# Layer norm statistics, the bias of layer 2 and the closing matmuls of a four-layer graph network

## The diff under test

In the handover the sum of squares and the mean come from bn_stats and bn_aggr on VectorE, one pair per tile. ScalarE takes one Sqrt per chunk and norm and VectorE a reciprocal. All five divisions stand ahead of the loop, the bias of layer 2 is added by GpSimd, and both weight products stand ahead of the loop on ScalarE. In the streams of layers 0, 1 and 3 the closing matmuls are gone: every matmul has stop=True, and VectorE waits for the joining matmul. The core of the diff:

```diff
-                                    rows[:, s % RING, row0[k]:row0[k] + AW], start=True, stop=False)
+                                    rows[:, s % RING, row0[k]:row0[k] + AW], start=True, stop=True, skip_group_check=True)
...
-            def closing(group):
-                for k in range(NC):
-                    ins = pe.matmul(pp[:, group % BANKS, k, 0:1], zeros[:, :], zeros[:, 0:1], start=False, stop=True)
-                ins.then_inc(S["closed"].sem, 1)
...
+    def gathered_by(c, k):
+        s0, m = chunks[c]
+        if k == m // 2:
+            return s0 + m
+        return s0 + min(2 * k + 3, m - 1)
...
-                dve.wait_ge(S["closed"].sem, S["closed"].at(group + 1))
+                dve.wait_ge(S["slot_sums"].sem, S["slot_sums"].at(gathered_by(c, k)))
...
-                link(dve.tensor_reduce(total[:, 0, ts], xres[:, ts, :], X, ALU.add))
-                link(dve.tensor_scalar(nmean[:, 0, ts], total[:, 0, ts], -1.0 / CH, None, ALU.mult))
+            def moments(i, r):
+                for t in range(i * CHUNK, (i + 1) * CHUNK):
+                    ins = dve.bn_stats(halves[:, r, t, :], (hres if r else xres)[:, t, :])
+                link(ins)
+                for t in range(i * CHUNK, (i + 1) * CHUNK):
+                    ins = dve.bn_aggr(both[:, r, t, :], halves[:, r, t, :])
+                link(ins)
+                link(dve.tensor_scalar(var[:, r, parts[i]], both[:, r, parts[i], 1], EPS, None, ALU.add))
...
-                dve.wait_ge(S["roots"].sem, S["roots"].at(2 * NORMS * i + 2 * r + 2))
-                link(dve.tensor_tensor(shift[:, r, ts], nmean[:, r, ts], rstd[:, r, ts], ALU.mult))
+                dve.wait_ge(S["roots"].sem, S["roots"].at(rooted[i, r]))
+                link(dve.reciprocal(rstd[:, r, ts], std[:, r, ts]))
+                link(dve.scalar_tensor_tensor(shift[:, r, ts], both[:, r, ts, 0], -1.0, rstd[:, r, ts], ALU.mult, ALU.mult))
...
             dve.wait_ge(S["zeroed"].sem, S["zeroed"].at(2))
+            for i in range(CHUNKS):
+                divide(i)
             finish(0)
+            deviation(0, 0)
+            finish(1)
+            if NORMS == 2:
+                moments_again(0)
             for i in range(CHUNKS):
+                at = i * CHUNK
+                if i + 1 < CHUNKS:
+                    deviation(i + 1, 0)
                 if NORMS == 2:
                     deviation(i, 1)
+                for t in range(max(at - 2, 0), at):
+                    evacuate(t)
+                if i + 2 < CHUNKS:
+                    finish(i + 2)
+                if NORMS == 2 and i + 1 < CHUNKS:
+                    moments_again(i + 1)
+                for t in range(at, at + 3):
+                    evacuate(t)
...
+            if n == 2:
+                pool.wait_ge(S["bias"].sem, S["bias"].at(16))
+                for i, ts in enumerate(parts):
+                    pool.wait_ge(S["steps"].sem, S["steps"].at(mark["divided", i]))
+                    z = sums[:, ts, :, 0:C]
+                    pool.tensor_tensor(z, z, bias[:, :].rearrange("p (h c) -> p h c", h=H).unsqueeze(1).to_broadcast([P, CHUNK, H, C]),
+                                       ALU.add).then_inc(S["biased"].sem, 1)
...
-                    ins = act.activation(sq[:, r, j, :], (hres if r else xres)[:, t, :], ACT.Square, bias=nmean[:, r, t:t + 1],
-                                         accum_out=ss[:, r, t:t + 1])
...
-                act.activation(var[:, r, ts], var[:, r, ts], ACT.Ln).then_inc(S["roots"].sem, 1)
-                act.wait_ge(S["roots"].sem, S["roots"].at(done + 1))
-                act.activation(rstd[:, r, ts], var[:, r, ts], ACT.Exp, scale=-0.5).then_inc(S["roots"].sem, 1)
+                act.activation(std[:, r, parts[i]], var[:, r, parts[i]], ACT.Sqrt).then_inc(S["roots"].sem, 1)
...
+            root(0, 0)
+            if NORMS == 2:
+                relus(0)
+            for k in range(NC):
+                weights(k)
             for i in range(CHUNKS):
+                if i + 1 < CHUNKS:
+                    root(i + 1, 0)
                 if NORMS == 2:
+                    root(i, 1)
+                    if i + 1 < CHUNKS:
+                        relus(i + 1)
+                for t in range(at, at + 5):
                     step(t)
```

More of the change, by code:

```diff
@@ L1540, in stream_edges @@
              "carry_read", "rescale", "shifted", "exps", "exps_back", "probs", "last_tops", "lasts", "chain",
-             "messages", "messages_too", "slot_sums", "closed", "added", "row_gate")
+             "messages", "messages_too", "slot_sums", "added", "row_gate")
     S = {name: sig("stream_" + name) for name in names}
@@ L1606, in stream_edges @@
         chosen = room("e_chosen", [P, 2, FOLDS, FS])
-        zeros = sb("m_zeros", [P, P], BF16, c2) if PAIRS else None
         line = sb("e_line", [P, 2, HALF * P], BF16, c2)
@@ L1793, in joining @@
                     ins = pe.matmul(pp[:, bass.ds(at, 1), k, 0:AW].rearrange("p a f -> p (a f)"), oh[:, s // 4 % 3, s % 4, :],
-                                    rows[:, s % RING, row0[k]:row0[k] + AW], start=False, stop=False)
+                                    rows[:, s % RING, row0[k]:row0[k] + AW], start=False, stop=True, skip_group_check=True)
                 ins.then_inc(S["slot_sums"].sem, 1)
-            def closing(group):
-                for k in range(NC):
-                    ins = pe.matmul(pp[:, group % BANKS, k, 0:1], zeros[:, :], zeros[:, 0:1], start=False, stop=True)
-                ins.then_inc(S["closed"].sem, 1)
             turns = (turn_scores, turn_ends, turn_carry, turn_back)
@@ L1818, in _ @@
                             joining(s0 + 4 * i - 1, group, before)
-                            closing(group - 1)
                     else:
@@ L1829, in _ @@
                         joining(s0 + 4 * i + 1, group + 1, middle)
-                        closing(group)
                         if i == m // 4 - 1:
-                            closing(group + 1)
                             opening(s0 + m - 1, group + 2)
-                            closing(group + 2)
                     else:
@@ L1890, in link @@
                 dve.wait_ge(S["chain"].sem, S["chain"].at(steps[0]))
-            if PAIRS:
-                dve.memset(zeros[:, :], 0.0)
             link(dve.memset(end[:, :, :], 0.0))
@@ L2116, in stream_edges @@
                       messages_too=SLOTS if NC == 2 else NG * len(BY_ACT), slot_sums=SLOTS,
-                      closed=SLOTS // 2 + NCH if PAIRS else 0, added=(SLOTS // 2 + NCH if PAIRS else SLOTS) + (NCH - 1) * NC, row_gate=NG - RB)
+                      added=(SLOTS // 2 + NCH if PAIRS else SLOTS) + (NCH - 1) * NC, row_gate=NG - RB)
         counts["own_summed"] = SLOTS // HALF if HALVES else NCH
@@ L2221, in handover @@
     ROWS = 4
-    names = ("steps", "top_turned", "top_exps", "weights", "zeroed", "weights_turned", "weights_copied", "squared", "relued", "squared_again",
+    names = ("steps", "top_turned", "top_exps", "weights", "zeroed", "weights_turned", "weights_copied", "relued", "biased",
              "roots", "added", "saved", "staged", "turned", "copied", "product", "evacuated", "bias")
     shared = dict(staged="tile_staged", turned="tile_turned", copied="tile_copied", product="tile_product", evacuated="tile_evacuated",
-                  squared="norm_squared", weights="weights_loaded", weights_turned="weights_turned", weights_copied="weights_copied",
+                  biased="norm_squared", weights="weights_loaded", weights_turned="weights_turned", weights_copied="weights_copied",
                   zeroed="weights_zeroed", bias="finish_loaded", steps="finish_steps", roots="norm_roots")
@@ L2230, in handover @@
     parts = [slice(t, t + CHUNK) for t in range(0, T, CHUNK)]
+    order = [(0, 0)]
+    for i in range(CHUNKS):
+        order += [(i + 1, 0)] if i + 1 < CHUNKS else []
+        order += [(i, 1)] if NORMS == 2 else []
+    rooted = {key: k + 1 for k, key in enumerate(order)}
     mark = {}
@@ L2242, in handover @@
         gb = sb("n_gb", [P, 2, 2], F32, c)
-        total, nmean, ss, var, rstd, shift = [sb("n_" + name, [P, NORMS, T], F32, c) for name in ("total", "nmean", "ss", "var", "rstd", "shift")]
-        sq = sb("n_sq", [P, 2, CHUNK, CH], F32, c)
+        halves = sb("n_halves", [P, NORMS, T, 6], F32, c)
+        both = sb("n_both", [P, NORMS, T, 2], F32, c)
+        var, std, rstd, shift = [sb("n_" + name, [P, NORMS, T], F32, c) for name in ("var", "std", "rstd", "shift")]
         hres = sb("n_hres", [P, T, CH], F32, c) if m == 3 else None
@@ L2255, in handover @@
         pt, pb = pw[0:H, 0, 0:P], pf[:, 0, 0:H]
[L2257 to L2267, removed]
         @block.vector
@@ L2276, in link, with divide @@
                 dve.wait_ge(S["steps"].sem, S["steps"].at(count[0]))
+            def divide(i):
+                z = sums[:, parts[i], :, 0:C]
```

(82 more changed lines are left out.)

## The computation

```python
h = maximum(layernorm(x), 0)          # (x - mean) / sqrt(var + 1e-5)
x = x + L0(h);  h = maximum(layernorm(x), 0)
x = x + L1(h);  h = maximum(layernorm(x), 0)
# layer 2: out = segment_sum(alpha * feats[edge_col]) + bias ; relu(out)
x = x + L2(h);  h = maximum(layernorm(x), 0)
# layer 3: x_norm = layernorm(h) * gamma + beta ; two attention convolutions on x_norm,
#          elu(concat) @ Wu + bu + h
x = x + L3(h)
```

## Baseline

| | |
|---|---|
| median of 3 runs | 4457.14 us |
| the profiled execution, its span | 4470.68 us, 4468.9 us |
| busy over the span: PE, DVE, ACT, POOL | 61%, 69%, 38%, 65% |
| gathers of layer 0 (L1648, 464): busy, mean of one, idle before them | 498.7 us, 1075 ns, 149.4 us |
| gathers of layer 3 (L1648, 464): busy, mean of one, idle before them | 516.9 us, 1114 ns, 251.9 us |
| opening matmuls (L1783), mean: layer 0, layer 3 | 617 ns, 447 ns |
| opening and joining matmuls of layer 3 (L1783, L1793): count | 1044 and 812 |
| stream of layer 0, 1225 to 1850 us: granted TensorE clock | 0.66 |
| stream of layer 3, 3620 to 4365 us: PE busy, DVE busy, granted clock | 609.67 us, 625.32 us, 0.91 |

### Its profile

One profiled execution on the slowest core, in us unless ns is written; L12 is line 12 of the kernel. 1 busy time (PEld: TensorE's weight loads), 2 busy tenths in 40 slices (PEclk: granted clock), 3 DMA queues, 4 the chain that ended last, 5 costly groups with the idle time before them and its releaser, 6 DMA issues. The chain is left out here.

```text
span 4468.9 us, 62487 instructions
## 1 busy us (share of the span) xinstructions
PE 2710.5 (61%) x13202; PEld 1847.1 (41%) x13202; DVE 3103.7 (69%) x10275; ACT 1709.9 (38%) x6730; POOL 2920.0 (65%) x2744
## 2 busy tenths in 40 slices
PE   2455400452187777447777753777775668888886
PEld 1233200231055455235455532444443346666664
DVE  8999800994266666636777665787876478888886
ACT  0111000000033333345666653333334645665665
POOL 0477776677777777667777762777772176677632
PEclk9766655565556666666776766566666878989999
DMA  1233200441244444234555523444442286777742
GB/s 57 103 126 118 90 2 16 159 161 59 69 127 129 129 129 128 30 101 133 145 144 143 140 39 94 126 130 127 128 127 31 91 241 199 204 213 206 204 111 66
DMA packets 253999, 533.50 MB, mean 119 GB/s; under 512 B 84266, under 2 KB 136958, under 8 KB 246302
## 3 DMA queue, kind: packets, MB, share of 16 engines
q0 software_dynamic: 130432, 316.07, 27.1%
q1 hardware_dynamic: 123236, 213.69, 14.3%
HBM read 499.12 MB, written 30.43 MB: 118 GB/s over the span
## 5 line engine op out<-in xcount | busy, mean ns | idle before, releaser
L1648 POOL DMA_INDIRECT rows.4<-feats,by_dst_other.1 x464 | 516.9, 1114 | 251.9 <-issue 198.2
L1648 POOL DMA_INDIRECT rows.3<-feats,by_src_other.1 x440 | 473.2, 1076 | 217.9 <-issue 127.1
L1648 POOL DMA_INDIRECT rows.1<-feats,by_dst_other.1 x464 | 498.7, 1075 | 149.4 <-issue 133.1
L1648 POOL DMA_INDIRECT rows.2<-feats,by_dst_other.1 x464 | 494.3, 1065 | 146.5 <-issue 131.4
L411 POOL DMA_INDIRECT by_dst_records<-k_rec.2,r_idx.2 x448 | 460.5, 1028 | 172.7 <-issue 133.6
L411 POOL DMA_INDIRECT by_src_records<-k_rec.1,r_idx.1 x416 | 427.4, 1027 | 188.9 <-issue 124.0
L1872 ACT ACTIVATE rows.4<-rows.4,xres.1 128x65 f32<-128x65 f32 x1856 | 448.0, 335 | 0.9
L1764 PE MATMUL m_p.3<-rows.3,m_oh.3 128*128 128x260 f32 x880 | 383.5, 586 | 24.7 <-DVE rows.3 L2034 24.6
L1872 ACT ACTIVATE rows.2<-rows.2,e_prob.2 128x33 f32<-128x33 f32 x1856 | 397.9, 314 | 0.0
L1783 PE MATMUL m_p.4<-rows.4,xres.1 128*128 128x264 f32 x1044 | 330.8, 447 | 94.5 <-DVE rows.4 L2034 67.3
L1783 PE MATMUL m_p.1<-rows.1,m_oh.1 128*128 128x260 f32 x522 | 267.8, 617 | 29.0 <-issue 16.6
(11 more groups left out here) (717 smaller groups left out, 6442.0 us busy)
## 6 DMA issues: line engine op xcount, KB each, us to landing
r_keys.1<-by_dst_key_rows SPq DMA_DIRECT2D x28, 1024.0 KB
r_keys.2<-by_src_key_rows SPq DMA_DIRECT2D x26, 1024.0 KB
e_line.1<-by_dst_own_row SPq DMA_DIRECT2D x29, 512.0 KB
e_line.2<-by_dst_own_row SPq DMA_DIRECT2D x29, 512.0 KB
e_line.4<-by_dst_own_row SPq DMA_DIRECT2D x58, 256.0 KB
r_lows.1<-by_dst_low_rows SPq DMA_DIRECT2D x28, 512.0 KB
e_line.3<-by_src_own_row SPq DMA_DIRECT2D x27, 512.0 KB
r_lows.2<-by_src_low_rows SPq DMA_DIRECT2D x26, 512.0 KB
```

The lines of the kernel that those rows point to most:

```text
L1648: pool.indirect_dma_start(out=rows[:, s % RING, :], out_offset=None, in_=feats, in_offset=bass.IndirectOffsetOnAxis(ap=g.other[:, s:s + 1] ...
```

## Measured

Change in run time: -1.3%.

The changed kernel took 4406.68 us in the median (4399.62 to 4409.24), the kernel before 4461.41 us in the runs beside it (4456.54 to 4471.45): ratio 0.9872, 95% interval 0.9849 to 0.9894, about 55 us less. The profiled executions took 4470.68 and 4409.24 us, their spans differ by 61.5 us.

What follows compares the result with a forecast made beforehand. The prediction took ScalarE to pace the second handover, and closings to matter only where the consumer sets the pace. Second handover, first handover and layer 3 summed to 4457 - 45 - 18 - 32 = 4362 us, range 4315 to 4412.

Steps and rivals of the forecast that it cites:

- ScalarE paces the old handovers: Second handover: squares and table loads on ScalarE make 10 us a chunk, 50 us in all.
- First handover: Block with one norm, stores taking 48 us for 25 tiles; 25 us of ScalarE loads and squares; minus 18 us.
- Second handover: Block where ScalarE loses squares and nearly all table loads, and the first tile starts earlier; minus 45 us.
- The estimate of 0.35 us for the statistics of a tile: Second handover: VectorE gains statistics for 50 tiles, 0.35 us each, estimated from the reduction's speed.
- the pace of 3 us a tile: Second handover: a tile would take about 3 us instead of 4.5.
- VectorE, ScalarE and TensorE would come out close together: Second handover: after the change the three engines would be about equally loaded, about 3 us a tile.
- the first tile would start earlier: Second handover: an earlier first tile, counted within the minus 45 us with no size of its own.
- Layers 0 and 1 unchanged: Streams of layers 0 and 1: GpSimd gathers back to back, 1.4 us each, so leaving out closings changes nothing.
- Layer 3: Stream where 522 closings hold TensorE 86 us and VectorE waits 54.8 us; a little over half counted, minus 32 us.
- The way to slower: Layer 3: TensorE's clock falls from 0.91 towards 0.66, adding 315 us of work, ending near 4490 us; slower: chance 0.04.

## Review

### Why the prediction was partly right: handovers carry the gain, closings carry none

The change came out 55 us faster (4461.41 to 4406.68 us, ratio 0.9872, 0.9849 to 0.9894), inside the forecast range of 4315 to 4412 us and near its slow end; the sum had been 95 us, and the width of the range took up what two of its three terms lacked. The main cause is the new handover, the block between two layers, above all the work that it takes off ScalarE: with the new block alone and all closings kept, the kernel took 4404.89 us (ratio 0.9886), and with the closings alone left out 4458.03 us (1.000). Within the blocks, leaving out 28 table loads of ScalarE brought 33.4 us by itself, of the 48.6 us that the whole change took off them.

**ScalarE paces the old handovers: held for the table loads.** The prediction said that squares at 0.5 us and table loads at 1.28 us on ScalarE set the pace. Replacing Ln and Exp by Sqrt and a reciprocal in the old block, which takes away 28 of 30 loads, shortened the two blocks by 33.4 us of the 36 that the loads make. The squares were never taken away by themselves. In the kernel before, each Ln and each Exp had a load of its own, 15 and 15; a load starts 0.01 us after the operation ahead of it ends, and the next operation 1.30 us after the load began (ScalarE's timeline of the kernel before):

```profile
3420.87 0.19 ACT L2379 ACTIVATION_READ_ACCUMULATOR n_sq.4<-xres.1,n_nmean.4 128x1 f32 x1
3421.07 1.28 ACT L2388 ACT_TABLE_LOAD   x1
3422.37 0.21 ACT L2388 ACTIVATE n_var.4<-n_var.4 128x5 f32<-128x5 f32 x1
```

The Trainium skill, "ScalarE: Activation LUTs", section "What ACT_TABLE_LOAD costs", gives about 1283 ns for a load. The trace agrees at 1283. The same section of the Trainium skill adds a drain of about 1380 ns for each switch to another set of functions. In this trace no such time shows on either side of a load. The Trainium skill's section "Table sets" on that page has ln then exp as one load. This kernel had two loads for each such pair, and the measurement decides.

**The parts do not add up.** Sqrt alone takes 33.4 us off the blocks, the statistics on VectorE with the new order and GpSimd's bias 36.2 us with Ln and Exp left in, both together 48.6 us and not 69.6. Once either has relieved ScalarE, something else is nearly as late. After the first tile is staged, the statistics and the new order bring 42.2 us by themselves and Sqrt on top of them 1.5; there TensorE is now the busiest engine, with 69.6 of the second block's 87.3 us. Ahead of the first staging, Sqrt on top of them saves 10.9 us; the likely reason, not tested apart, is that each step there waits for the one before. How much of the 42.2 is the statistics and how much the order was not tried apart.

**First handover: 18 us forecast, 17.6 measured.** The size was right, but in part by luck: the prediction counted 25 us of loads and squares and took 18 of them without saying what would hold back the rest. Sqrt alone brings 12.0 us of it.

**Second handover: 45 us forecast, 31.0 measured.** The estimate of 0.35 us for the statistics of a tile held (1.73 us for five), and the pace of 3 us a tile was near: stores spread over 77.2 us, 3.2 us a tile, against 4.5 before. That VectorE, ScalarE and TensorE would come out close together did not hold: from the first staging on TensorE was busy for 69.6 us, VectorE for 44.5, ScalarE for 40.3. The step that failed is that the first tile would start earlier: it was staged 41.1 us after the block's start, 41.5 before. The prediction let VectorE lose the bias and put what GpSimd does in its place at nothing. All five divisions now stand first, and GpSimd adds the bias beside them: 14.6 us for divisions that take 7.6 alone, 3.83 us for a rectified add that takes 1.49. With the bias back on VectorE the first staging came at 34.3 us and the block took 125.2 us instead of 128.4. The Trainium skill, "SBUF — State Buffer", section "Who interferes with whom", says that a VectorE instruction with two SBUF inputs contends with a GpSimd instruction that reads SBUF. The trace agrees, with a median division of 3.83 us beside the additions.

**Layers 0 and 1 unchanged: held.** Their stretches from first to last add took 627.6 and 624.2 us before, 626.6 and 624.0 after, though TensorE lost 261 closings in each. That the gathers set the pace fits: in layer 0 they started over 638.7 us before and 640.5 after, and waited about 8 us for TensorE in either. No run changed the gathers.

**Layer 3: 32 us forecast, nothing measured that can be told from zero.** This is the term that failed. The prediction took 54.8 us of waiting that the profile puts down to the closing, the zero matmul that ends each pair's sum, and counted a little over half of it as the closing's price. The wait belongs to the whole sum ahead of it: without closings VectorE waited 56.8 us for the joining and opening matmuls in the changed kernel, and 55.4 us where the closings alone were left out. With the closings alone left out the time did not move (ratio 1.000, 7 us at most by the interval), and with the new handover and all closings layer 3 took 727.9 us, against 731.4 in the changed kernel. VectorE was busy for 624 to 626 us of the stretch with and without closings. Zero matmuls put back with nobody waiting for them made TensorE 12 us busier and left the kernel at 4408.16 us. And 522 closings of 164 ns were not 86 us of TensorE: its busy time fell by 21 us, as they had overlapped with other matmuls. One pair of closings and the joining matmuls ahead of it, in the kernel before:

```profile
3902.95 1.97 PE L1793 MATMUL m_p.4<-rows.4,xres.1 128*128 128x264 f32 x4
3904.71 0.24 PE L1800 MATMUL m_p.4<-m_zeros.3 128*128 128x1 bf16 x2
```

**The way to slower did not come.** It was that TensorE, less busy without closings, would be granted a lower clock in layer 3. That clock was 0.91 before and 0.92 after.

### What to carry to other kernels

When two operations load the same engine in a chain of hand-offs, price them together: here each alone brought two thirds or more of the blocks' gain, and the second then brought little. A wait that a profile puts down to the last small operation of a group need not be that operation's price; ask what the waiter would wait for without it. Before a few microseconds of a long stretch are read from one trace of each kernel, look at how the stretch varies over executions that do not differ in it.

### What the runs showed of the hardware that was not expected

- VectorE slows down beside GpSimd's additions: a 128x1280 division went from 1.49 to 3.83 us in the median, and back to 1.5 when the additions left GpSimd. Whether GpSimd slows too is open: each of its five additions took 3.88 to 3.91 us, and the last did so although VectorE's rectified add ended 1.4 us into it. The timeline shows smaller victims too: adding epsilon to 128x5 took 1.79 us instead of 0.17 and ended with a later addition of GpSimd.
- The statistics are cheap: five tiles of 128x256 took 1.73 us on VectorE, and folding them 0.44 us, against 1.49 us for the sum behind the mean alone by a reduction.
- Layer 3's 730 us scattered by 17 us over eight profiled executions, with no clear order between those with and without closings, while layers 0 and 1 stayed within 6 us.
